# Graph attention in fp32 accuracy: the low pass of weights times V as column-tiled pairs, batched over four steps

## The edit

The low pass no longer runs inside every step. After every fourth step TensorE waits for the four `low` tiles and runs the pass for the four steps at once. The two 128-row blocks of a step, which were two full matmuls with 128 columns of V (high and low part, bf16) into all 128 rows of the bank, are now a pair: each has the 64 columns of V's high part only, block 0 writes rows 0 to 63, block 1 rows 64 to 127. The product of the low weights with the low part of V isn't made any more. `vb_scr`, `v_bf` and `vb_sb` hold 64 columns instead of 128, and VectorE no longer makes their second half. `low` has eight buffers instead of four. ScalarE waits for the high pass (`high_used`) and for `low_done` before it writes a `high` buffer again, where it waited for `pv_done`; VectorE waits for `pv_done` before it writes a `low` buffer, and TensorE for `low_done` before it writes a turned tile.

```diff
@@ -157,7 +157,7 @@
         low = [sb(f"low{s}", [P, BANK], BF16) for s in range(RING)]
         short = [sb(f"short{s}", [P, BANK], BF16) for s in range(RING)]
         v_hl = [sb(f"v_hl{u}", [P, H, CB, 2, DK], F32R) for u in range(2)]
-        v_bf = [sb(f"v_bf{u}", [P, H, CB, 2, DK], BF16) for u in range(2)]
+        v_bf = [sb(f"v_bf{u}", [P, H, CB, DK], BF16) for u in range(2)]
         ps_x = [ctx.enter_context(nc.psum_tensor(f"ps_x{c}", [P, BANK], F32)) for c in range(CD)]
         ps_p = [ctx.enter_context(nc.psum_tensor(f"ps_p{s}", [P, BANK], F32)) for s in range(4)]
         ps_v = [ctx.enter_context(nc.psum_tensor(f"ps_v{s}", [P, BANK], F32)) for s in range(2)]
@@ -256,7 +256,7 @@
                                      v_hl[u][:, :, t].rearrange("p h s k -> p h (s k)").bitcast(F32))\
                             .then_inc(v_stored[u], 16)
                 sp.dma_start(vb_scr[:, :, bass.ts(n, CB), :].rearrange("h p b k -> p h b k"),
-                             v_bf[u][:].rearrange("p h b s k -> p h b (s k)")).then_inc(v_stored[u], 16)
+                             v_bf[u][:]).then_inc(v_stored[u], 16)
 
             with sp.Fori(0, CHUNKS // 2 - 1) as r:
                 chunk(r, 0)
@@ -361,7 +361,7 @@
                             copy_x(n + 1, 1 - u)
                         act.wait_ge(v_made, n * CB + (t + 1))
                         nc.scalar.copy(v_hl[u][:, :, t, 0, :], heads(ps_v[t % 2]))
-                        nc.scalar.copy(v_bf[u][:, :, t, 0, :], heads(ps_v[t % 2])).then_inc(v_high, 1)
+                        nc.scalar.copy(v_bf[u][:, :, t, :], heads(ps_v[t % 2])).then_inc(v_high, 1)
                         continue
                     act.wait_ge(projected, n * TILES + (t + 1))
                     if not first or t >= RING:
@@ -396,9 +396,7 @@
 
                         dve.wait_ge(v_high, n * CB + (t + 1))
                         nc.vector.tensor_tensor(v_hl[u][:, :, t, 1, :], heads(ps_v[t % 2]),
-                                                v_hl[u][:, :, t, 0, :].bitcast(F32), ALU.subtract)
-                        nc.vector.tensor_tensor(v_bf[u][:, :, t, 1, :], heads(ps_v[t % 2]),
-                                                v_bf[u][:, :, t, 0, :], ALU.subtract).then_inc(v_low, 1)
+                                                v_hl[u][:, :, t, 0, :].bitcast(F32), ALU.subtract).then_inc(v_low, 1)
                         continue
 
                     dve.wait_ge(short_done, n * TILES + (t + 1))
@@ -441,6 +439,8 @@
     HIGH_LAG = LAG + 2
     PV_LAG = LAG + 3
     TRING = 4
+    LOW_RING = 8
+    LOW_BATCH = 4
     TILES = 2 * S_UNIT
     EXPS = 2 * E_UNIT
     OUT_AT = PV_LAG + STEPS - RS
@@ -458,10 +458,10 @@
             return ctx.enter_context(nc.semaphore(name))
 
         v_sb = [sb(f"v_sb{h}", [P, N // P, 2 * DK], F32R) for h in range(2)]
-        vb_sb = [sb(f"vb_sb{h}", [P, N // P, 2 * DK], BF16) for h in range(2)]
+        vb_sb = [sb(f"vb_sb{h}", [P, N // P, DK], BF16) for h in range(2)]
         row = [[sb(f"row{h}{b}", [P, N]) for b in range(QB)] for h in range(2)]
         high = [sb(f"high_w{s}", [P, 2, G], F32R) for s in range(TRING)]
-        low = [sb(f"low_w{s}", [P, 2, G], BF16) for s in range(TRING)]
+        low = [sb(f"low_w{s}", [P, 2, G], BF16) for s in range(LOW_RING)]
         wo_sb = sb("wo_sb", [P, H, O])
         ext = sb("ext", [P, 2, QB, S_ROW])
         nmax = sb("nmax", [P, 2, QB])
@@ -493,6 +493,7 @@
         t_made = sem("t_made")
         high_done = sem("high_w_done")
         low_done = sem("low_w_done")
+        high_used = sem("high_used")
         pv_done = sem("pv_done")
         o_copied = sem("o_copied")
         y_made = sem("y_made")
@@ -670,6 +671,9 @@
                 if j % (STEPS // E_ROW) == 0 and k == 0 and b == 0:
 
                     pe.wait_ge(exp_done, EXPS * i + (h * E_UNIT + E_ROW + c + 1))
+                if k == 0 and b == 0 and due(RS * i + t + 1 - T_RING):
+
+                    pe.wait_ge(low_done, RS * i + (t + 1 - T_RING))
                 last = nc.tensor.transpose(ps_t[t % T_RING][:, k, b * P:(b + 1) * P],
                                            row[h][b][:, (2 * j + k) * P:(2 * j + k + 1) * P], ident[:])
                 if k == 1 and b == QB - 1:
@@ -685,17 +689,21 @@
                         pe.wait_ge(y_scaled[h], QB * i)
                 pe.wait_ge(high_done, RS * i + (t + 1))
                 for k in range(2):
-                    nc.tensor.matmul(ps_oy[h][:, 0, :], v_sb[h][:, 2 * j + k, :], high[t % TRING][:, k, :],
-                                     start=(j == 0 and k == 0), stop=False)
-
-            def low_times_v(i, t, k):
-
-                h, j = t // STEPS, t % STEPS
-                if k == 0:
-                    pe.wait_ge(low_done, RS * i + (t + 1))
-                last = nc.tensor.matmul(ps_oy[h][:, 0, :], vb_sb[h][:, 2 * j + k, :], low[t % TRING][:, k, :],
-                                        start=False, stop=(j == STEPS - 1 and k == 1))
-                if k == 1:
+                    last = nc.tensor.matmul(ps_oy[h][:, 0, :], v_sb[h][:, 2 * j + k, :], high[t % TRING][:, k, :],
+                                            start=(j == 0 and k == 0), stop=False)
+                last.then_inc(high_used, 1)
+
+            def low_times_v(i, t):
+
+                if t % LOW_BATCH != LOW_BATCH - 1:
+                    return
+                pe.wait_ge(low_done, RS * i + (t + 1))
+                for u in range(t + 1 - LOW_BATCH, t + 1):
+                    h, j = u // STEPS, u % STEPS
+
+                    for k in range(2):
+                        last = nc.tensor.matmul(ps_oy[h][k * DK:(k + 1) * DK, 0, :], vb_sb[h][:, 2 * j + k, :],
+                                                low[u % LOW_RING][:, k, :], start=False, stop=(j == STEPS - 1))
                     last.then_inc(pv_done, 1)
 
             def times_wo(i, h):
@@ -726,8 +734,8 @@
                             cross(i, s, k)
                     for k in range(2):
                         lagged(turn, LAG, i, s, scoring, 1, k)
-                        lagged(low_times_v, PV_LAG, i, s, scoring, k)
                     lagged(high_times_v, HIGH_LAG, i, s, scoring)
+                    lagged(low_times_v, PV_LAG, i, s, scoring)
                     for h in range(2):
                         if s == OUT_AT + 1 + h * STEPS and due(i):
                             times_wo(i - 1, h)
@@ -752,7 +760,8 @@
                 act.wait_ge(t_made, RS * i + t + 1)
                 if due(RS * i + t + 1 - TRING):
 
-                    act.wait_ge(pv_done, RS * i + (t + 1 - TRING))
+                    act.wait_ge(high_used, RS * i + (t + 1 - TRING))
+                    act.wait_ge(low_done, RS * i + (t + 1 - TRING))
                 nc.scalar.copy(high[t % TRING][:], ps_t[t % T_RING][:]).then_inc(high_done, 1)
 
             def copy_o(i, h):
@@ -831,7 +840,10 @@
             def low_part(i, t):
 
                 dve.wait_ge(high_done, RS * i + (t + 1))
-                nc.vector.tensor_tensor(low[t % TRING][:], ps_t[t % T_RING][:], high[t % TRING][:].bitcast(F32),
+                if due(RS * i + t + 1 - LOW_RING):
+
+                    dve.wait_ge(pv_done, RS * i + (t + 1 - LOW_RING))
+                nc.vector.tensor_tensor(low[t % LOW_RING][:], ps_t[t % T_RING][:], high[t % TRING][:].bitcast(F32),
                                         ALU.subtract).then_inc(low_done, 1)
 
             def add_sums(i, h):
@@ -901,7 +913,7 @@
     k_scr = nc.dram_tensor("k_scr", [H // 2, 2 * DK, N], F32).ap()
     kx_scr = nc.dram_tensor("kx_scr", [H // 2, 2, 2 * DK, N], BF16).ap()
     v_scr = nc.dram_tensor("v_scr", [H, P, N // P, 2 * DK], F32).ap()
-    vb_scr = nc.dram_tensor("vb_scr", [H, P, N // P, 2 * DK], BF16).ap()
+    vb_scr = nc.dram_tensor("vb_scr", [H, P, N // P, DK], BF16).ap()
     y_scr = nc.dram_tensor("y_scr", [N // (QB * P), QB, P, O], F32).ap()
     with ExitStack() as ctx:
         sh = Shared(nc, ctx, N)
```

## The computation

```python
def reference(x, adj, Wks, Wqs, Wvs, Wo):      # x 4096x256, adj 4096x4096, 8 heads of 64
    adj = jnp.maximum(adj, jnp.eye(n))
    keys = jnp.einsum('nj,hjk->hnk', x, Wks)
    queries = jnp.einsum('nj,hjk->hnk', x, Wqs)
    values = jnp.einsum('nj,hjk->hnk', x, Wvs)
    atts = jnp.einsum('hqk,hmk->hqm', queries, keys) / key_dim ** 0.5
    atts = atts - 1e+16 * (1.0 - adj)[None, :, :]
    atts = jax.nn.softmax(atts, axis=-1)
    y = jnp.einsum('hqm,hmk,hko->qo', atts, values, Wo)
    return _layernorm(x + y, axis=-1, eps=1e-05)
```

## The kernel as it stood

| what | value |
|---|---|
| median of 3 | 3185.64 us |
| the profiled execution's own time | 3183.28 us |
| its span | 3181.7 us |
| granted TensorE clock, mean | 0.992 of full speed |
| TensorE matmul busy | 3097.7 us (97%) |
| TensorE weight loads busy | 2679.7 us (84%) |
| VectorE busy | 2718.2 us (85%) |
| ScalarE busy | 2523.0 us (79%) |
| GpSimd busy | 966.8 us (30%) |
| chain that ended last | TensorE 78%, issue 8%, ScalarE 4%, VectorE 2% |

### One profiled run, no edit

One profiled execution on the slowest core, in us unless ns is written; L12 is line 12 of the kernel. 1 busy time (PEld: TensorE's weight loads), 2 busy tenths in 40 slices (PEclk: granted clock), 3 DMA queues, 4 the chain that ended last, 5 costly groups with the idle time before them and its releaser, 6 DMA issues.

```text
span 3181.7 us, 80779 instructions
## 1 busy us (share of the span) xinstructions
PE 3097.7 (97%) x23488; PEld 2679.7 (84%) x23488; DVE 2718.2 (85%) x6872; ACT 2523.0 (79%) x4729; POOL 966.8 (30%) x945
## 2 busy tenths in 40 slices
PE   8869999999999999999999999999999999999998
PEld 3328888888888888888888888888888888888887
DVE  4439898989898989898989999998989888888886
ACT  5537888888888888888888888888888888888887
POOL 0013223322332233223322333233323433433432
PEclk9979999999999999999999999999999999999999
DMA  9995333223344333223335332233236323323320
GB/s 275 315 310 186 115 112 124 95 108 112 124 144 191 112 124 109 97 109 124 116 127 204 125 120 86 107 125 124 82 125 240 112 89 112 120 81 112 120 82 17
DMA packets 162526, 422.46 MB, mean 133 GB/s; under 512 B 23488, under 2 KB 106432, under 8 KB 126912
## 3 DMA queue, kind: packets, MB, share of 16 engines
q1 hardware_dynamic: 151104, 384.36, 34.1%
q0 software_dynamic: 11392, 37.76, 3.4%
HBM read 346.55 MB, written 71.30 MB: 131 GB/s over the span
## 4 chain that ended last, share of the span: by engine, by line
PE 78%; issue 8%; ACT 4%; DVE 2%; DVEq 1%; POOL 0%; ACTq 0%; POOLq 0%
PE ps_t L673 24%; PE ps_s L652 14%; PE ps_s L660 12%; PE ps_oy L696 12%; PE ps_oy L688 12%; PE ps_oy L706 3%; ACT high_w L756 2%; ACT row L748 1%; DVE rinv L843 1%; DVE row L820 0%; DVE ext L820 0%; DVE low_w L834 0%; ACT L756 0%; DVEq L818 0%; DVEq L833 0%
## 5 line engine op out<-in xcount | busy, mean ns | idle before, releaser
L673 PE MATMUL ps_t<-ident,row 128*128 128x128 f32 x8192 | 1890.8, 272 | 1.6 <-ACT row L748 1.6
L834 DVE TENSOR_TENSOR low_w<-ps_t,high_w 128x512 bf16<-128x512 f32 x2048 | 1412.0, 690 | 288.0 <-ACT high_w L756 263.3
L756 ACT CAST high_w<-ps_t 128x512 fp32r<-128x512 f32 x2048 | 1183.1, 586 | 511.5 <-PE ps_t L673 428.7
L820 DVE CUSTOM_DVE_ANT_0 row<-ps_s,mask 128x512 f32<-128x512 f32 x2048 | 1394.9, 681 | 38.6 <-PE ps_s L660 21.0
L748 ACT ACTIVATE row<-row,nmax 128x1024 f32<-128x1024 f32 x1024 | 1186.7, 1159 | 28.6 <-DVE nmax L828 28.6
L673 PEld LDWEIGHTS ps_t<-ident,row 128*128 128x128 f32 x8192 | 1142.7, 140 | 77.7 <-ACT row L748 1.8
L110 POOL TENSOR_SCALAR mask<-stage 128x2048 bf16<-128x2048 f32 x256 | 481.4, 1892 | 1786.1 <-DVE ext L820 1659.3
L696 PE MATMUL ps_oy<-low_w,vb_sb 128*128 128x256 bf16 x4096 | 1005.1, 273 | 0.1
L660 PE MATMUL ps_s<-kx_sb,qx_sb 128*128 128x256 bf16 x4096 | 1002.3, 272 | 0.0
L688 PE MATMUL ps_oy<-high_w,v_sb 128*128 128x256 f32 x4096 | 986.0, 322 | 0.4 <-ACT high_w L756 0.4
L652 PE MATMUL ps_s<-k_sb,q_sb 128*128 128x512 f32 x2048 | 853.5, 417 | 39.4 <-PEq L144 17.9
(11 more groups left out here) (46 smaller groups left out, 1013.6 us busy)
## 6 DMA issues: line engine op xcount, KB each, us to landing
stage<-in_adj_dram SPq DMA_DIRECT2D x256, 1024.0 KB, 7.0
v_scr<-v_hl SPq DMA_DIRECT2D x32, 512.0 KB, 3.6
v_sb<-v_scr SPq DMA_DIRECT2D x8, 2048.0 KB, 11.9
y_scr<-total POOLq DMA_DIRECT2D x48, 256.0 KB, 2.6
total<-y_scr POOLq DMA_DIRECT2D x48, 256.0 KB, 7.0
q_scr<-high SPq DMA_DIRECT2D x32, 256.0 KB, 2.5
vb_scr<-v_bf SPq DMA_DIRECT2D x8, 1024.0 KB, 6.7
q_sb<-q_scr SPq DMA_DIRECT2D x128, 64.0 KB, 2.3
```

The source lines that it names most:

```text
L673: last = nc.tensor.transpose(ps_t[t % T_RING][:, k, b * P:(b + 1) * P], row[h][b][:, (2 * j + k) * P:(2 * j + k + 1) * P], ident[:])
L756: nc.scalar.copy(high[t % TRING][:], ps_t[t % T_RING][:]).then_inc(high_done, 1)
L820: nc.vector.tensor_tensor_reduce(row[h][b][:, c * S_W:(c + 1) * S_W], ps_s[m % S_RING][:], mask[b][:, c * S_W:(c + 1) * S_W], 1.0, 3e38, A ...
L834: nc.vector.tensor_tensor(low[t % TRING][:], ps_t[t % T_RING][:], high[t % TRING][:].bitcast(F32), ALU.subtract).then_inc(low_done, 1)
```

## Forecast, written ahead of the run

The prediction took TensorE as the limit: 225 us gained from pairs less 154 us for tile-shape changes leaves 71 us, plus some 5 us in the projections, giving 3110 us, range 3030 to 3240.

## On the chip

The edit saved 1.1% of the run time.

The changed kernel takes 3150.2 us (median, 3149.5 to 3151.08) against 3185.1 us; the ratio is 0.989 (95% interval 0.987 to 0.991), 35 us less. The forecast was 3110 us, 75 us less.

The account below looks back on a forecast made before the run.

Parts of the forecast that it names:

- the projections: In the projections: storing V in bf16 once and one VectorE subtract less per block may give some 5 us, an estimate.
- that pairs overlap and transposes may stand together: TensorE's steps: four pairs take 0.44 us if their tiles stream together, neighbouring transposes cost nothing; 225 us gained in all.
- that changing the tile shape twice costs about 0.30 us per batch: TensorE around each batch: two tile-shape changes at 0.15 us each, 0.30 us per batch, 154 us in all.
- the net of the two: TensorE's batches: 225 us gained by the pairs less 154 us for tile-shape changes leaves 71 us.
- that VectorE doesn't take over: VectorE's floor of 1.21 us a step stays under a new mean step of 1.31 us, so it doesn't take over.
- 13.8 us of waits for VectorE: Half rounds: TensorE works without a gap, its waits for VectorE before score matmuls summing to 13.8 us between 200 and 3170 us.

## Afterwards

### Why it became faster, and by half of what was forecast

**Main cause.** The change made the kernel 35 us faster (3150.2 against 3185.1 us) because the two 64-column matmuls of a pair run together: a pair costs 0.11 us of issue where two full matmuls cost 0.22. With the same batches but full 128-column matmuls the kernel took 3198.1 us, 48 us more. The records show the two matmuls of a pair starting 3 to 4 ns apart and the pairs about 0.11 us apart (the start times in us, of the low matmuls of one batch and of the two matmuls around it):

```
high                          1617.371
low, rows 0-63 / rows 64-127  1617.581 / 1617.584
                              1617.714 / 1617.718
                              1617.823 / 1617.827
                              1617.933 / 1617.936
scores of the next step       1618.138
```

The Trainium skill says in "TensorEngine Tiling (Array Packing)", Key Properties, that different tiles can execute their weight loads and matmuls in parallel; for the matmuls the trace agrees, with 3 to 4 ns between the starts.

That the gain is no larger has three causes of size: the pairs' net gain was 17 us smaller than forecast, VectorE took another 17 us, and 11 us more went into other stalls; the projections gave 4 us more than forecast.

**Right: that pairs overlap and transposes may stand together.** The forecast took 0.11 us for a pair and nothing for neighbouring transposes. A step without a low pass takes 1.126 us, 0.214 less than the 1.34 of before, which is two matmuls of 0.107 and nothing more.

**Right: that changing the tile shape twice costs about 0.30 us per batch.** It is 0.315 us: 0.12 us on the low matmuls (0.56 us for four pairs of 0.109) and 0.20 us on the score matmul behind them (0.43 us for 0.23). The forecast took 0.15 us for either change, a choice between nothing and the 0.163 us by which a matmul outlives its issue, with part of a weight load besides; the way in came out lower and the way out higher, so that the sum fits is partly luck. On the way out the score matmul's weight load starts with its matmul (both at 1606.37 us) and not 0.12 us ahead of it, as in a plain step. With a batch of two steps the batch took 0.34 us instead of 0.56, and the score matmul behind it the same 0.43 us; with full matmuls in the batch both extras vanished. So the cost goes with the change of shape, once in and once out, whatever the number of pairs. The Trainium skill says in "TensorEngine Tiling (Array Packing)", Key Properties, that changing the tiling mode, and not just the tile, drains TensorE; the trace fits this, with 0.12 and 0.20 us for a change of mode and pairs 0.11 us apart within it, but it shows no drain as such.

**Too large by 17 us: the net of the two.** This term was mis-sized. The forecast had 0.44 - 0.30 = 0.14 us per batch, 71 us. Measured in undisturbed steps it is 5.36 - 5.255 = 0.105 us, 54 us: the removed matmuls were 0.107 us each and not 0.11, and the changes of shape 0.315 us. At a gain that is the difference of two terms, 5% on each moves it by a quarter.

**Too small: the projections.** Storing V in bf16 once and making it once gave 9 us (first score matmul done at 222.2 instead of 231.5 us), not 5. Over all traces this gain is 6 to 10 us; no run changed the projections alone.

**Wrong: that VectorE doesn't take over.** This step failed. It compared VectorE's 1.21 us, as a mean, with a mean step of 1.31 us, and so put its cost at nothing. (Both means leave out the longer steps at places 7 and 11: a half round of before took 22.87 us, 1.43 us a step, and by 41.56 of 46 us VectorE was busy for 1.29 us of it. The 1.21 us is its pace without a gap.) But the batch makes steps uneven: three of 1.13 us and one of 1.88. In the short ones TensorE is faster than VectorE, and there are only two score buffers between them. With VectorE's subtract halved the changed kernel took 3094.8 us, 55 us less, and the kernel before, with the same cut, 3146.3 us, 38.5 us less. So 17 us of VectorE's part came with the change, 15 of them in two steps of each half round that were undisturbed before (1.34 us) and now take 1.21 and 1.16 us instead of 1.13. With batches of eight steps more is lost: TensorE's own order saves 81 us there by the measured 0.315 us per batch, yet the kernel took 3270.3 us, 120 us more than with four. Its short steps fall to VectorE's 1.21 us, but the largest loss, 1.15 us in one step of each half round, is one in which VectorE itself waits 1.01 us for ScalarE. The Trainium skill warns in "TensorEngine Tiling (Array Packing)", PSUM Bottleneck, that tiling speeds up TensorE but not the emptying of PSUM, which may become the limit after a 4x speedup; here 1.21 us per step on VectorE, which reads both kinds of PSUM tiles, meets short steps that went only from 1.34 to 1.13 us.

**Overlooked: the stall that was already there.** The forecast read 13.8 us of waits for VectorE and took TensorE to be the limit without a gap. One step in each half round was 0.32 us too long before and 0.36 us after, over 40 us in all. It begins on ScalarE: scaling y (0.85 us) and an exp (1.16 us) stand in its order ahead of the copy that VectorE waits for, 0.84 us in the changed kernel and 0.98 us in the kernel before. With the scaling cut to 32 of 256 columns the changed kernel took 3104.7 us, 45.5 us less; the kernel before wasn't run so. The change didn't make this stall and made it 0.04 us longer.

Sum: 54 us from TensorE's order and 9 us from the projections would be 63 us; 17 us went to VectorE; 35 us were measured. Of the 11 us left over 5 are the longer stall on ScalarE (0.04 x 128); the rest lies in the first steps of a round, where the means exceed the medians by more than before, and wasn't traced to a cause.

### What to carry to other kernels

A column-tiled pair halved the issue time of two matmuls here, but going into the other tile shape and back cost 0.32 us, as much as three pairs save: tile only in batches, and count one entry and one exit per batch. Then compare the shortest step that the batching leaves with the pace of every engine that shares a small ring with TensorE, not the mean step, and look for places where another engine's burst of work (here ScalarE's scaling and exp) falls into a run of short steps. And read stalls from the distance between matmuls of the same kind by place in the loop: where matmul ends are modelled, the view of waits shows 18 us where halving VectorE's subtract gave back 55.

### What the runs showed of the hardware

- Entering a 128x64 column tiling from full matmuls cost 0.12 us, leaving it to an fp32r matmul 0.20 us, much the same for batches of two, four and eight steps (0.34, 0.56 and 0.99 us of low matmuls, 0.43 us for the score matmul behind each).
- A bf16 weight load of 64 columns took no less time than one of 128 (109 ns against 98), and did not slow the pairs, 0.11 us apart.
- A single column-tiled matmul of 256 columns takes as long in the records, whose matmul ends are modelled, as a full one (279 ns against 273); only the overlap gains.
- Larger batches aren't simply better: two, four and eight steps per batch gave 3252.9, 3150.2 and 3270.3 us.
